# Attention on one core: products with V in pairs, and a copy moved behind two adds

**Trace summary.** How to read it: one execution, slowest core, us unless ns; L and a number is a source line. 1 busy time by engine, 2 the same in 40 slices (tenths; PEclk the granted TensorE clock), 3 DMA queues, 4 the chain that set the end, 5 groups by cost and what they waited for, 6 DMA issues and landing times. The chain is left out here.

```text
span 4346.7 us, 100831 instructions
## 1 busy us (share of the span) xinstructions
PE 4134.2 (95%) x36439; PEld 3308.3 (76%) x36439; DVE 2917.2 (67%) x5861; ACT 2167.9 (50%) x3119; POOL 2546.6 (59%) x1027
## 2 busy tenths in 40 slices
PE   7799979999999999999999997789999999999997
PEld 3477758888888888888888885567777778787876
DVE  6465559999999999999999995634444443344333
ACT  5322248888888888888888883211111111111111
POOL 1422159999999999999999995700000053146312
PEclk9999979999999999999999998889999999999999
DMA  8444389999999999999999985620100021012100
GB/s 290 167 174 145 145 299 343 327 342 341 341 342 337 339 332 343 337 326 336 347 341 325 338 321 167 226 59 33 54 29 29 30 84 57 30 54 88 56 29 30
DMA packets 316356, 905.82 MB, mean 208 GB/s; under 512 B 39488, under 2 KB 137808, under 8 KB 246560
## 3 DMA queue, kind: packets, MB, share of 16 engines
q1 hardware_dynamic: 305120, 867.71, 58.4%
q0 software_dynamic: 11072, 36.01, 2.7%
HBM read 792.44 MB, written 111.16 MB: 208 GB/s over the span
## 5 line engine op out<-in xcount | busy, mean ns | idle before, releaser
L935 POOL TENSOR_TENSOR unit<-unit,mask 128x1920 f32<-128x1920 f32 x512 | 1961.6, 3892 | 140.6 <-DMA unit<-in_bias 81.4
L1091 DVE CUSTOM_DVE_ANT_0 unit<-score_ps,unit 128x1024 f32<-128x1024 f32 x1024 | 1246.7, 1217 | 132.5 <-PE score_ps L956 86.5
L1032 ACT ACTIVATE unit<-unit,neg_max 128x2048 f32<-128x2048 f32 x512 | 1027.7, 2007 | 19.3 <-DVE neg_max L1106 19.3
L971 PE MATMUL turn_ps<-eye,unit 128*128 128x128 f32 x8192 | 996.3, 275 | 0.9 <-ACT unit L1032 0.6
L971 PEld LDWEIGHTS turn_ps<-eye,unit 128*128 128x128 f32 x8192 | 910.9, 141 | 104.1 <-DVE probs_t L1113 29.3
L1039 ACT COPY probs_t<-turn_ps 128x512 f32<-128x512 f32 x1280 | 719.0, 584 | 341.7 <-PE turn_ps L971 341.7
L1588 PE MATMUL ff_fp<-ff_ht,w 128*128 128x512 f32 x3072 | 768.6, 399 | 28.4 <-DVE ff_ht L1695 13.3
L1600 PE MATMUL ff_acc<-w,ff_hid 128*128 128x512 f32 x3072 | 758.4, 396 | 1.2 <-DVE ff_hid L1706 1.2
L1588 PEld LDWEIGHTS ff_fp<-ff_ht,w 128*128 128x128 f32 x3072 | 576.7, 189 | 173.7 <-issue 20.8
L1600 PEld LDWEIGHTS ff_acc<-w,ff_hid 128*128 128x128 f32 x3072 | 577.2, 188 | 141.7 <-issue 1.6
L956 PE MATMUL score_ps<-k_stack,q_stack 128*128 128x512 f32 x2048 | 619.9, 424 | 34.9 <-DVE part_max L1091 19.1
(11 more groups left out here) (214 smaller groups left out, 3298.9 us busy)
## 6 DMA issues: line engine op xcount, KB each, us to landing
unit<-in_bias SPq DMA_DIRECT2D x512, 1024.0 KB, 9.7
mask<-mask_dram SPq DMA_DIRECT2D x128, 512.0 KB, 7.8
q_stack<-q_dram SPq DMA_DIRECT2D x512, 64.0 KB, 5.4
k_stack<-k_dram SPq DMA_DIRECT2D x128, 256.0 KB, 8.0
mask_dram<-mask_bf SPq DMA_DIRECT2D x32, 512.0 KB, 3.7
q_dram<-qk_parts SPq DMA_DIRECT2D x32, 512.0 KB, 3.1
k_dram<-qk_parts SPq DMA_DIRECT2D x32, 512.0 KB, 2.8
ff_res<-x_dram SPq DMA_DIRECT2D x16, 1024.0 KB, 5.5
```

The source lines that it names most:

```text
L935: nc.gpsimd.tensor_tensor(unit[u][:, 0:POOLED], unit[u][:, 0:POOLED], mask[r % 2][:, 0:POOLED], ALU.add).then_inc(unit_masked, 1)
L971: last = nc.tensor.transpose(at[:, kk * P:(kk + 1) * P], src[:, keys], keep.eye[:])
L1032: nc.scalar.activation(unit[u][:], unit[u][:], ACT.Exp, bias=neg_max[:, u:u + 1], accum_out=total[:, t, h:h + 1]).then_inc(exp_done, 1)
L1091: nc.vector.tensor_tensor_reduce(out=unit[u][:, cols], in0=score_ps[half][:], in1=unit[u][:, cols], scale=1.0, scalar=LOWEST, op0=ALU.add, ...
```

**Old kernel.**

| | before |
|---|---|
| time, median of 3 | 4339.49 us |
| time of the profiled execution | 4348.42 us |
| its span | 4346.7 us |
| TensorE matmul / weight load busy | 95% / 76% |
| VectorE / ScalarE / GpSimd busy | 67% / 50% / 59% |
| from 1000 to 1500 us: TensorE, VectorE, ScalarE, GpSimd busy | 499.21, 462.92, 420.17, 480.14 us |
| from 1000 to 1500 us: granted TensorE clock, DMA busy share | 1.00, 0.99 |

**Computes.**

```python
scores = jnp.einsum('bhqd,bhkd->bhqk', q / math.sqrt(HEAD_DIM), k)
scores = scores + attention_bias
scores = jnp.where(src_mask, -jnp.inf, scores.astype(jnp.float32))
probs = jax.nn.softmax(scores, axis=-1).astype(v.dtype)
ctx = jnp.einsum('bhqk,bhkd->bhqd', probs, v)
```

**Change tried.** In even slots TensorE makes no product with V; in odd slots it makes two quarters, one after the other. On VectorE the copy of group 1 stays between the two adds in odd slots; in even slots it comes after both adds and the maximum.

```diff
--- before.py
+++ after.py
@@ -1000,7 +1000,9 @@
                         turn(s0 + m // HG, (m // HG) % 2, m % HG)
                     m = j - PV_LAG
                     if not (begin and m < 0) and not (end and m >= 0):
-                        weigh(s0 + m // HG, (m // HG) % 2, m % HG)
+                        if m % 2:
+                            for c in (m % HG - 1, m % HG):
+                                weigh(s0 + m // HG, (m // HG) % 2, c)
                     m = j - LAG - HG + 1
                     if m % HG == 0 and not (begin and m < 0) and not (end and m >= 0):
                         turn_inverse(s0 + m // HG, (m // HG) % 2)
@@ -1138,13 +1140,14 @@
                     mine = []
                     if not (begin and m < 0) and not (end and m >= 0):
                         mine = BY_DVE[m % HG % 2]
-                    for x in mine[:1]:
-                        take(s0 + m // HG, (m // HG) % 2, m % HG, x, m % HG == 0)
+                    ahead = 1 if j % 2 else 0
+                    for x in mine[:ahead]:
+                        take(s0 + m // HG, (m // HG) % 2, m % HG, x, False)
                     if not end:
                         add(s0 + j // HG, (j // HG) % 2, j % HG, 1)
                         maximum(s0 + j // HG, (j // HG) % 2, j % HG)
-                    for x in mine[1:]:
-                        take(s0 + m // HG, (m // HG) % 2, m % HG, x, False)
+                    for x in mine[ahead:]:
+                        take(s0 + m // HG, (m // HG) % 2, m % HG, x, m % HG == 0)
 
                 for j in range(NU):
                     slot(0, j, True, False)
```

**After the run.** New time over old: 1.0461, so slower.

The kernel after takes 4539.86 us (median of 4 runs, 4537.17 to 4551.06) against 4340.69 us for the kernel before in the same comparison: ratio 1.0461, 95% interval 1.0445 to 1.0478, or 199 us more. The forecast was 4450 us, between 4405 and 4488 us.

What follows compares the result with a forecast made beforehand. The attention was taken as one long chain of slot pairs, held up by VectorE's copy at 4.5 us; with the odd slot's remaining work a pair takes about 8.4 us, not 7.96: +110 us over 256 pairs, 4450 us (4405 to 4488).

Steps and rivals of the forecast that it cites:

- the two waits: TensorE in the odd slot: scores' second half waits for VectorE's second add, first transposes for the copy's bank until 4.5 us.
- VectorE's chain: Attention pair, from the even scores through both adds and small maximum to the copy's end: 4.34 us, 4.5 with the maximum.
- Saving of 0.37 us per pair: TensorE's loads idle 0.17 to 0.20 us each turn to 32-column products and back; turning once in two slots saves 0.37 us.
- From the odd transposes to the next even scores: Rest of the odd slot: 1.9 to 2.1 us transposes, twice 0.81 plus 0.2 us products, 0.12 for every fourth slot's inverse.
- The way to a faster kernel: Attention waits stay hidden behind TensorE's queue; GpSimd's 3.83 us a slot bounds the pair: 7.66 us, about 4275 us; faster: 0.12.

**Why the prediction was right in its direction and wrong in its size.**

The forecast was 4450 us, 110 us more than before, and the kernel took 4539.86 us, 199 us more. The forecast named the two waits that came; the term that was too small is VectorE's chain.

**The main cause, as forecast.** Before, TensorE went from one task to the next: its matmuls waited 4.0 of 1500 us for others. With no product with V in the even slot it is back at the next scores 2.7 us after the even ones. But VectorE needs about 3.8 us, counted the same way, to add both halves and so empty the buffer of the second half. TensorE loads nothing for 0.88 us there and for 0.66 us more ahead of the odd slot's transposes (151.2 and 113.6 us in 171 pairs), and its two quarters at the end of the odd slot can't be brought forward to fill the gap, as its order is fixed. The waits outweigh the 0.37 us that pairing saves: the kernel takes 199 us more (4539.86 us, ratio 1.0461). Five runs show it from three sides. The products with V in pairs alone cost 153 us (4497.2 us), the moved copy alone 6 us (4350.03 us). With 0.88 us of extra transposes in each even slot the kernel after took 4532.26 us, where a bound on TensorE would have added 225 us. And leaving out VectorE's mask addition (it adds the mask to the last 128 keys, between the two adds) took 106 us from the kernel after (4434.01 us) and nothing from the kernel before (ratio 0.9989).

That last run shows that VectorE did not set the pace before. What did is less sure: TensorE's matmuls were busy 499 of 500 us, but GpSimd was busy or waiting for a DMA nearly all the time too, and the DMA share was 0.99. No run parts these three; the cause of the loss doesn't hang on it.

**Saving of 0.37 us per pair at the turns to and from the products with V: right.** The idle time of the weight loads at the turns to and from the 32-column products fell from 139.1 to about 63 us in 1500 us, which is 0.74 and 0.37 us per pair. Some of it was given back: the 64 loads of two quarters took 1.69 us in a row, where twice 32 had taken 1.62 us. By the Trainium skill, TensorEngine Tiling (Array Packing), section Key Properties, "Changing tiling mode (not just tile) drains the TensorE"; the trace agrees in that the kernel before has 0.17 us of idle before the products and 0.20 us behind them on average (63.2 us in 375 times, 75.9 us in 376), and none to speak of between scores and transposes, which have the same 128*128 form.

**VectorE's chain from the even scores to the copy's end, 4.5 us: the step that failed.** The forecast let the odd slot's transposes start when VectorE had done first add, mask addition, second add, small maximum (of the two halves' maxima) and copy. It added up 0.93 us to the first add and the bare durations, 4.34 us, and 0.16 us for the small maximum. The path was right and the term too small: the trace after has 4.78 to 4.89 us from the even scores to these transposes, 4.84 us on average of 60 pairs. One of them, by starts: 0.93 us to the first add, 1.15 us to the mask addition, 0.52 us to the second add, 1.34 us to the maximum, 0.10 us to the copy, 0.69 us of copy and 0.06 us to the transposes. Missing were 0.22 us in which the second add waits for the result of the mask addition, about 0.1 us between the second add and the maximum, behind the read of the accumulator, and 0.06 us from the copy's end to the transposes; starts that overlap the operation ahead gave about 0.1 us back. In the kernel before, the copy stood behind the mask addition, and the second add behind it had no wait:

```profile
1511.51 0.29 DVE L1100 TENSOR_TENSOR score_ps<-score_ps,mask 128x128 f32<-128x128 f32 x1
1511.71 0.68 DVE L1113 COPY probs_t<-turn_ps 128x512 f32<-128x512 f32 x1
1512.31 1.21 DVE L1091 CUSTOM_DVE_ANT_0 unit<-score_ps,unit 128x1024 f32<-128x1024 f32 x1
```

Moving the copy away laid that wait bare. The operations themselves kept their durations. The 0.34 us per pair between 4.5 and 4.84 us are 87 us in 256 pairs, nearly all of the 89 us by which the forecast was short.

**From the odd transposes to the next even scores, 3.7 to 3.9 us and 0.12 us on average for the inverse of the softmax sums, which every fourth slot transposes: the size was right.** The trace has 3.80 us without the inverse and 4.02 us with it, 3.91 us on average. With 4.84 us ahead of it in place of 4.5, the pair is 8.75 us, where 1500 us and 342 exponentials give 8.77 us, and the loss is (8.75 - 7.96) x 256 = 202 us, against 199 us measured.

**Two waits in the odd slot, for the second add and for the copy's bank: both came.** They lie one behind the other, and the later one sets the time. Most of the loss comes with the first alone (153 us with only the products in pairs). The moved copy costs 6 us where TensorE comes late and 43 us on top of the pairing (4539.86 against 4497.2 us), so the two parts' costs don't add up (153 + 6 is 159 us, not 199). The Trainium skill, TensorEngine Tiling (Array Packing), section PSUM Bottleneck, warns: "After 4× TensorE speedup, PSUM copy may become bottleneck". No run here makes TensorE faster. What the trace shows is that a new order of the same work can do it too: VectorE's work on PSUM, hidden behind TensorE's before, became the limit.

**The way to a faster kernel, 4275 us with the pair bounded by GpSimd at 7.66 us: it did not come.** It asked that TensorE's queue hide the waits, but the program fixes the order there, and the wait stands ahead of all work that could fill it. Its sum was off as well: 0.30 us less in 256 pairs is 77 us, which gives about 4263 us. GpSimd's idle time grew from 57.2 to 187.4 us in 1500 us, and the DMA share fell from 0.99 to 0.92; both follow the slower pairs, since leaving out VectorE's mask addition, which changes neither GpSimd's work nor the DMAs, brought back 106 us.

**What to carry to other kernels.**

When work of the busiest engine is gathered from two slots into one, compare the short slot with the other engines' round through its buffers, not the average of the two: here 2.7 us of TensorE work met a round of 3.8 us with a single buffer per half. For such a round, read the distances between starts in the trace rather than add durations, and add the wait between an operation and the one that reads its result wherever the work that stood between them moves away. A quick test of the theory is to give the idle engine more work: if the time stays, it was not the bound.

**What the runs showed of the hardware.**

In the kernel after, VectorE's second add reads what the mask addition just ahead of it wrote, and waits for its semaphore. It started 0.52 us after the mask addition's start, though that takes 0.29 us, with 0.22 us of idle, 171 times in 1500 us. In the kernel before, an independent copy behind the same mask addition started 0.18 to 0.21 us after it, with no idle. The Trainium skill, VectorE: DVE Perf Modes, section The DRAIN you can't avoid, says of a row of eight copies that "the semaphore costs nothing extra here"; for this dependent pair the trace shows 0.22 us. No run parts the semaphore's share from that of the dependence.

A wait can be put down to an engine that was done long before. In 86 of 171 pairs the profile names ScalarE's exponential as what ended the transposes' wait. In the pair shown here it had ended 0.73 us earlier, and what had just ended was VectorE's copy:

```profile
1510.91 2.01 ACT L1034 ACTIVATE unit<-unit,neg_max 128x2048 f32<-128x2048 f32 x1
1512.84 0.69 DVE L1115 COPY probs_t<-turn_ps 128x512 f32<-128x512 f32 x1
1513.65 1.75 PEld L971 LDWEIGHTS turn_ps<-eye,unit 128*128 128x128 f32 x16 [0.70 <-ACT unit L1034]
```

With the copy left where it was and only the products in pairs, the transposes had neither wait.

The granted clock of TensorE was 1.00 in the attention both before and after (its upper level, 2.4 GHz), although TensorE's matmuls were busy 460 instead of 499 us of 500, so the attention's loss doesn't come from the clock.
